# Tokenise stage of an audio tower: matmuls by halves, quarters and 32-row parts of the array, and the softmax chain over two turns

## The chip, the cores and the metric

The kernel runs on one core of one Trainium2 chip. It is written by hand for each engine: TensorE (PE: matmuls; PEld: its weight loads), VectorE (DVE), ScalarE (ACT), GpSimd (POOL) and SyncE (SP, here the queue that issues all DMAs). The engines run side by side and wait for each other only by semaphores. The metric is the device time of one execution in microseconds (us); lower is better.

## The reference

The input is 128 samples of 8192 numbers, read as 2 channels of 4096. Five stages follow one another: tokenise, an attention with L1 distances, routed layers, a causal attention, and a mixture of experts. Only the first concerns the change. Per sample it computes:

```
y = relu(bn(conv1d(x, w1 [16,2,3], stride 1, pad 1)));  y = maxpool(y, 8)      # 16 x 512
y = relu(bn(conv1d(y, w2 [64,16,3], stride 1, pad 1))); y = maxpool(y, 4)      # 64 x 128
q, k, v = Wq y + bq, Wk y + bk, Wv y + bv                                       # 8, 8, 64 x 128
y = gamma * (v softmax(q' k)') + y
y = bn(conv1d(y, w3 [128,64,4], stride 2, pad 1))                               # 128 tokens x 64
```

## The kernel before, in words

`tokenise` (line 113 on) works through 16 groups of 8 samples. The first convolution takes 48 rows of input (three shifted copies, "taps", of 8 samples x 2 channels) against a weight of 128 rows, block by block, so 128 output rows are 8 samples x 16 channels. Its pooled result `h1` is [128, 514]. The second convolution wants, for each pair of samples (g = 0 to 3), 3 taps x 32 rows, so `stack()` (line 201) copies `h1` within SBUF into `taps` [96, 4, 512] by 12 DMAs of 32 rows x 2 KB. Queries and keys of a pair of samples lie on the same 128 partitions: the keys of each sample of the pair are kept in a copy of their own, so that one matmul over all 128 rows gives the energies of both. Weights with two or eight blocks are padded with zeros.

A turn (`run`, line 167) has three groups in flight: the first convolution of group n + 2, the second of n + 1, attention and third convolution of n. It is cut into 12 steps; each engine goes through its own steps in order, and the order within an engine is that of the code. Step 0 to 7: a first-convolution matmul of 512 columns into one of two PSUM banks (L359) and its pooling on VectorE (L261). Step 1 and 2: q and keys (L365, L366, L369); 3: energies (L374); 4: their maximum (L281); 5: exp (L320); 7: normalise (L287) and values (L379, L290); 9: transposes (L391, L331); 10: the sum over values (L399, L294); 11: third convolution (L407, L336). The second convolution (L386, L270) stands at steps 6, 8, 9 and 10. ScalarE writes `h1` (L327) at step 7 and `h2` (L312) at step 0.

SyncE's queue is in program order: in each turn it waits for the last first-convolution matmul, issues the three input loads of the next group but one (L197 to L199), waits for the last pool of the second convolution, and issues `stack()` (L205). An f32 matmul shows in the trace as two instructions ("passes") on PE and two on PEld.

Of the kernel before, what the change touches and what calls it, by code (L numbers as in the profile page):

```python
# [13 lines left out]
P = 128  # L14
# [3 lines left out]
D = 64  # L18
# [93 lines left out]

def tokenise(nc, A, h, PS, early):
# [7 lines left out]
    with ExitStack() as ctx:  # L121
        p = Part(nc, ctx, "tok")
        w1 = p.sb("w1", [P, P])
        w2 = p.sb("w2", [96, P])
        w3 = p.sb("w3", [P, 2, 4, P])
        wq = p.sb("wq", [P, P])
        wk = p.sb("wk", [P, 2, P])
        wv = p.sb("wv", [P, P])
        bqk = p.sb("bqk", [P, 3])
        bv = p.sb("bv", [P, P])  # L130
# [9 lines left out]
        xin = p.sb("xin", [P, 2, LEN])  # L140
        h1raw = p.sb("h1raw", [P, L1_LEN])
# [7 lines left out]
        prob = p.sb("prob", [P, 2 * GP, L2_LEN])  # L149
        probT = p.sb("probT", [P, 2 * GP, L2_LEN])  # L150
        nmax = p.sb("nmax", [P, 2 * GP])
        total = p.sb("total", [P, 2 * GP])
        h3 = p.sb("h3", [P, GP, L2_LEN + 2])
        s = p.sems("weights half_set veps root scale rows folded shift0 shift edges_a edges_b warm "
                   "h1 h2 q_psum k_psum q k e v_psum v nmax exp recip norm pT probT out h3 c3 done taps")
        x_in = [p.sem(f"x_in{j}") for j in range(2)]
        conv1_psum = [p.sem(f"conv1_psum{j}") for j in range(2)]
        pool1 = [p.sem(f"pool1_{j}") for j in range(2)]
        conv2 = [p.sem(f"conv2_{j}") for j in range(2)]
        pool2 = [p.sem(f"pool2_{j}") for j in range(2)]  # L160
        loads = [(w1[:], A.c1_w), (w2[:], A.c2_w), (w3[:], A.c3_w), (wq[:], A.tok_wq), (wk[:], A.tok_wk),
                 (wv[:], A.tok_wv), (bqk[:], A.tok_bqk), (bv[:], A.tok_bv), (gamma[:], A.gamma),
                 (ident[:], A.ident), (cols[:], A.norm_cols)]
        CONV2_AT = (6, 8, 9, 10)
        CH = LEN // 512

        def run(eng, step):


            def turn(n, j, loaded):  # L170
                for k in range(CH + GP):
                    step(n, j, k, loaded)
            turn(-2, 0, 0)
            turn(-1, 1, 0)
            turn(0, 0, 1)
            turn(1, 1, 1)
            with eng.Fori(1, GROUPS // 2 - 1) as i:
                turn(2 * i, 0, i + 1)
                turn(2 * i + 1, 1, i + 1)
            turn(GROUPS - 2, 0, GROUPS // 2)  # L180
            turn(GROUPS - 1, 1, GROUPS // 2)
# [5 lines left out]
        with nc.Block() as block:  # L187
            @block.sync
            def _(sp):
                for dst, src in loads:  # L190
                    sp.dma_start(dst, src).then_inc(s.weights, 16)
                sp.wait_ge(s.edges_a, 1)

                def load(n, j):

                    rows = A.x_rows[bass.ds(n * 16, 16), :]
                    sp.dma_start(xin[0:16, j, 1:LEN], rows[:, 0:LEN - 1]).then_inc(x_in[j], 16)  # L197
                    sp.dma_start(xin[16:32, j, :], rows).then_inc(x_in[j], 16)
                    sp.dma_start(xin[32:48, j, 0:LEN - 1], rows[:, 1:LEN]).then_inc(x_in[j], 16)  # L199

                def stack():

                    for g in range(GP):
                        for tap in range(3):
                            sp.dma_start(taps[32 * tap:32 * tap + 32, g, :], h1[32 * g:32 * g + 32, tap:tap + L1_LEN])\  # L205
                                .then_inc(s.taps, 16)
# [6 lines left out]
                sp.wait_ge(s.h1, 1)  # L213
                stack()
                with sp.Fori(1, GROUPS // 2) as i:
                    for j in range(2):

                        sp.wait_ge(conv1_psum[1], (2 * i + j - 1) * (CH // 2))
# [17 lines left out]
            def _(dve):  # L236
# [18 lines left out]
                def step(n, j, k, loaded):  # L255
                    c, f = n + 2, n + 1
                    if there(c) and k < CH:
                        dve.wait_ge(conv1_psum[k % 2], c * (CH // 2) + k // 2 + 1)
                        if k == 0:
                            dve.wait_ge(s.h1, c)  # L260
# [1691 lines left out]
```

## Time and profile before

| | us |
|---|---|
| median of 3 runs | 6044.15 (6043.51 to 6046.8) |
| the profiled execution | 6046.49 |
| its span, first to last instruction | 6044.8 |
| busy in it: PE, DVE, ACT | 5669.9 (94%), 5331.8 (88%), 5047.9 (84%) |
| tokenise stage, 0 to 429: PE, DVE, ACT busy | 373.0, 221.7, 106.1 |
| the rest, 429 to 6044.8: PE, DVE, ACT busy | 5296.9, 5110.1, 4941.9 |

The busy time is what each engine spent in its own instructions, and their share is a mean over five stages with different limits. The tokenise stage is 7% of the span. TensorE's clock was granted at 0.97 of full speed in it and at 0.99 in the rest.

### The profile page before, as it was taken

The numbers are of one execution on the slowest core, as the hardware profiler recorded it, in microseconds if no ns is written. First come the engines' busy times: TensorE is split into PE (matmuls) and PEld (weight loads), VectorE is DVE, ScalarE is ACT, GpSimd is POOL, SyncE is SP. The second block draws the span as 40 slices with busy tenths as digits, with TensorE's granted clock in tenths as the row PEclk, the third lists the DMA queues.
The fourth block names the chain that finished last, engine by engine and source line by source line (L and its number), as shares of the span: only waits on it lengthen the run. The fifth ranks groups of instructions, "written<-read, shape, count | busy, mean of one in ns | idle before, by whom it ended". The sixth has DMA issues, their size and how long they took to land. (4 is left out here: it accounts for less than half of the span.)

```text
span 6044.8 us, 133940 instructions
## 1 busy us (share of the span) xinstructions
PE 5669.9 (94%) x50978; PEld 2414.6 (40%) x50998; DVE 5331.8 (88%) x9266; ACT 5047.9 (84%) x7359; POOL 216.0 (4%) x210
## 2 busy tenths in 40 slices
PE   8979999999999999999999999999999778998878
PEld 4543333333333333333333333333333356666633
DVE  5549999999999999999999999999999759999877
ACT  2229999999999999999999999999999649999944
POOL 0000000000000000000000000000000020000011
PEclk9989999999999999999999999999999889999989
DMA  5311111111111111111111111111111100000000
GB/s 110 62 31 27 34 32 32 32 33 33 33 33 33 33 33 33 33 33 33 33 33 33 32 33 31 33 33 33 33 33 33 50 0 1 0 0 0 1 11 18
DMA packets 194185, 181.53 MB, mean 30 GB/s; under 512 B 43458, under 2 KB 176802, under 8 KB 184226
## 3 DMA queue, kind: packets, MB, share of 16 engines
q1 hardware_dynamic: 193570, 172.92, 11.6%
q8 instruction: 436, 7.14, 0.5%
q14 instruction: 179, 1.47, 0.1%
HBM read 88.93 MB, written 71.30 MB: 27 GB/s over the span
## 5 line engine op out<-in xcount | busy, mean ns | idle before, releaser
L837 ACT ACTIVATE l_tiles<-l_qs,l_nxh 128x1024 f32<-128x1024 f32 x3584 | 3783.1, 1138 | 286.4 <-PE banks L867 254.1
L867 PE MATMUL banks<-l_tiles,l_window 128*32 128x512 f32 x32768 | 3604.3, 594 | 69.0 <-DVE l_tiles L781 38.5
L781 DVE TENSOR_SCALAR l_tiles<-l_qs,l_xT 128x1024 f32<-128x1024 f32 x4608 | 3188.7, 746 | 126.8 <-PE banks L867 117.5
L867 PEld LDWEIGHTS banks<-l_tiles,l_window 128*32 128x32 f32 x32768 | 1018.0, 110 | 2462.7 <-issue 2235.1
L1345 ACT ACTIVATE ca_pr<-ca_sc,ca_nmax 128x128 f32<-128x128 f32 x1024 | 397.4, 398 | 4.7 <-DVE ca_nmax L1315 4.7
L99 POOL TENSOR_TENSOR l_ln_rstd<-l_ln_var,l_ln_minus_half 128x2 f32<-128x2 f32 x64 | 81.1, 1267 | 4154.9 <-DVE l_ln_var L734 4154.9
L684 DVE SCALAR_TENSOR_TENSOR banks<-banks,l_xterm,l_terms 128x128 f32<-128x128 f32 x768 | 222.3, 349 | 4.4 <-PE banks L867 4.4
L702 DVE TENSOR_TENSOR l_a<-l_a,l_den 128x512 f32<-128x512 f32 x256 | 175.1, 684 | 45.0 <-issue 45.0
L879 PEld LDWEIGHTS banks<-l1w_ident,l_a 128*128 128x128 f32 x1024 | 108.3, 141 | 241.8 <-issue 239.1
L1345 ACT ACTIVATION_READ_ACCUMULATOR ca_pr<-ca_sc,ca_nmax 128x1 f32 x1024 | 202.8, 198 | 0.0
L1410 PE MATMUL banks<-caw_ident,ca_pr 128*128 128x128 f32 x1024 | 140.8, 281 | 60.7 <-DVE ca_pr L1296 60.6
L879 PE MATMUL banks<-l1w_ident,l_a 128*128 128x128 f32 x1024 | 172.6, 286 | 23.4 <-issue 21.5
L261 DVE TENSOR_REDUCE tok_h1raw<-banks 128x64 f32<-128x512 f32 x128 | 86.9, 689 | 113.0 <-PE banks L359 108.7
L802 ACT ACTIVATE l_a<-banks 128x512 f32<-128x512 f32 x256 | 148.9, 582 | 42.8 <-DVE banks L684 42.8
L691 DVE TENSOR_REDUCE l_den<-l_a 128x4 f32<-128x516 f32 x256 | 174.7, 682 | 0.7 <-ACT l_a L802 0.7
L1296 DVE SCALAR_TENSOR_TENSOR ca_pr<-ca_pr,caw_later,ca_tot 128x1024 f32<-128x1024 f32 x128 | 164.5, 1285 | 4.5
L1315 DVE TENSOR_REDUCE ca_nmax<-ca_sc 128x8 f32<-128x1024 f32 x128 | 156.2, 1220 | 4.4
L1312 DVE TENSOR_TENSOR ca_sc<-banks,caw_mask 128x1024 f32<-128x1024 f32 x128 | 155.9, 1218 | 3.4 <-PE banks L1402 2.4
L1458 PE MATMUL banks<-ca_prT,ca_v 128*64 128x128 f32 x2048 | 138.6, 277 | 20.8 <-ACT ca_prT L1368 20.7
L1425 PE MATMUL banks<-ca_xT,caw_wqk 64*128 64x256 f32 x1024 | 149.8, 412 | 7.1 <-DVE ca_k L1318 3.8
L675 DVE TENSOR_TENSOR l_v<-banks,l1w_bv 128x1024 f32<-128x1024 f32 x128 | 154.0, 1203 | 0.0
L811 ACT ACTIVATE l_aS<-banks 128x512 f32<-128x512 f32 x256 | 147.8, 577 | 3.1 <-PE banks L879 3.1
(269 smaller groups left out, 4997.6 us busy)
## 6 DMA issues: line engine op xcount, KB each, us to landing
l_bounce<-l_a SPq DMA_DIRECT2D x1024, 64.0 KB, 2.0
l_eT<-l_bounce SPq DMA_DIRECT2D x256, 256.0 KB, 3.1
tok_taps<-tok_h SPq DMA_DIRECT2D x192, 64.0 KB, 2.0
tok_xin<-in_x_rows_dram SPq DMA_DIRECT2D x32, 255.9 KB, 7.2
tok_xin<-in_x_rows_dram SPq DMA_DIRECT2D x16, 256.0 KB, 6.3
out_dram<-h SPq DMA_DIRECT2D x16, 256.0 KB, 2.6
rtw_wr<-in_rt_wr_dram SPq DMA_DIRECT2D x1, 2064.0 KB
exw_select_f<-in_ex_select_dram SPq DMA_DIRECT2D x1, 1024.0 KB, 6.7
```

Of the source, the lines that this page charges most:

```text
L675: nc.vector.tensor_tensor(v[:, b, :], PS[:, 4 + 2 * b:6 + 2 * b, :].rearrange("p a c -> p (a c)"), bv[:], ALU.add).then_inc(s.v, 1)
L684: nc.vector.scalar_tensor_tensor(out=logits, in0=logits, scalar=xterm[:, bank, c:c + 1], in1=terms[:, c // 2], op0=ALU.subtract, op1=ALU.add)\
L691: nc.vector.tensor_reduce(den[:, slot, :], a[:, slot, :, 0:T + 1], AX.X, ALU.add).then_inc(s.total, 1)
L702: nc.vector.tensor_tensor(e, e, spread(den[:, slot, :], 2, T), ALU.mult).then_inc(s.norm, 1)
L781: nc.vector.tensor_scalar(tiles[:, m, c, :], qs[:, j, :], xT[:, j, 0, key:key + 1], 0.0, ALU.subtract, ALU.max).then_inc(s.tile_vector, 1)
L837: nc.scalar.activation(tiles[:, m, c, :], qs[:, j, :], ACT.Abs, scale=0.5, bias=nxh[:, j, key:key + 1]).then_inc(s.tile_scalar, 1)
L867: mm = nc.tensor.matmul(PS[32 * c:32 * c + 32, bank % 2, :], window[:, hh, BANK_QUADS - 1 - kq:BANK_QUADS - 1 - kq + 32], tiles[:, m, :, h ...
L879: mm = nc.tensor.transpose(PS[:, 2, c * T:(c + 1) * T], a[:, slot, c, 0:T], ident[:])
L1296: nc.vector.scalar_tensor_tensor(out=pr[:, e], in0=pr[:, e], scalar=later[:, 0:1], in1=spread(tot[:, e], 2, TOK), op0=ALU.mult, op1=ALU.mult)\
L1312: nc.vector.tensor_tensor(sc[:, e], PS[:, 2:4, :].rearrange("p a (h t) -> p (a h) t", t=TOK), spread(mask[:], 1, HEADS), ALU.add).then_inc ...
L1315: nc.vector.tensor_reduce(nmax[:, e], sc[:, e], AX.X, ALU.max, negate=True).then_inc(s.nmax, 1)
L1345: last = nc.scalar.activation(pr[:, e, c, :], sc[:, e, c, :], ACT.Exp, bias=nmax[:, e, c:c + 1], accum_out=tot[:, e, c:c + 1])
```

## The change

The input is kept in two halves of length (2048 each) on rows 0 to 47 and 64 to 111; the first convolution is two matmuls of 48 rows, one in each row half of the array, into the two banks. `taps` holds the two samples of a pair in the two row halves, so the second convolution is four matmuls in the four quarters. q and keys are computed into column halves, without the padded copy of the keys. The energies of a sample are a matmul of 32 rows. The third convolution is two matmuls of 64 rows side by side. For this layout `stack()` has 24 DMAs of 16 rows x 2 KB and the input load 6 of 16 rows x 8 KB; the weights come by 24 loads instead of 11. Key and value evictions move from VectorE to ScalarE. The turn is not cut into steps any more, and a fourth group is in flight: transposes, sum over values and third convolution of group n - 1 stand in turn n. SyncE issues `stack()` as soon as `h1` is written, and the input loads behind it. `h2` is kept twice. The core of the diff:

```diff
...
-        taps = p.sb("taps", [96, GP, L1_LEN])
+        taps = p.sb("taps", [P, GP, L1_LEN])
...
-        h2 = p.sb("h2", [P, GP, L2_LEN])
-        q = p.sb("q", [P, GP, L2_LEN])
-        keys = p.sb("keys", [P, GP, 2, L2_LEN])
+        h2 = p.sb("h2", [P, 2, GP, L2_LEN])
+        q = p.sb("q", [P, 2, L2_LEN])
+        keys = p.sb("keys", [P, 2, L2_LEN])
...
+        half = [slice(0, 64), slice(64, 128)]
+        live = [slice(0, 48), slice(64, 112)]
+        loads = [(w1[half[r]], A.c1_w[0:64]) for r in range(2)]
+        for r in range(2):
+            for b in range(2):
+                loads += [(w2[64 * r + 16 * tap:64 * r + 16 * tap + 16, half[b]], A.c2_w[32 * tap:32 * tap + 16, 0:64])
+                          for tap in range(TAPS)]
+        loads += [(bqk[half[r]], A.tok_bqk[0:64]) for r in range(2)]
+        loads += [(w3[:], A.c3_w), (wq[:], A.tok_wq), (wk2[:], A.tok_wk), (wv[:], A.tok_wv),
+                  (bv[:], A.tok_bv[0:1, :].rearrange("o c -> c o")), (gamma[:], A.gamma),
+                  (ident[:], A.ident), (cols[:], A.norm_cols)]
+        CH = HALF_LEN // 512
...
@@ the loads and the copies (SyncE)
-                    sp.dma_start(xin[0:16, j, 1:LEN], rows[:, 0:LEN - 1]).then_inc(x_in[j], 16)
-                    sp.dma_start(xin[16:32, j, :], rows).then_inc(x_in[j], 16)
-                    sp.dma_start(xin[32:48, j, 0:LEN - 1], rows[:, 1:LEN]).then_inc(x_in[j], 16)
+                    for tap in range(TAPS):
+                        for r in range(2):
+                            first, last = HALF_LEN * r + tap - 1, HALF_LEN * (r + 1) + tap - 1
+                            a, b = max(first, 0), min(last, LEN)
+                            sp.dma_start(xin[64 * r + 16 * tap:64 * r + 16 * tap + 16, j, a - first:b - first], rows[:, a:b])\
+                                .then_inc(x_in[j], 16)
...
-                        for tap in range(3):
-                            sp.dma_start(taps[32 * tap:32 * tap + 32, g, :], h1[32 * g:32 * g + 32, tap:tap + L1_LEN])\
-                                .then_inc(s.taps, 16)
+                        for b in range(2):
+                            src = h1[32 * g + 16 * b:32 * g + 16 * b + 16, :]
+                            r = b ^ (g % 2)
+                            for tap in range(TAPS):
+                                sp.dma_start(taps[64 * r + 16 * tap:64 * r + 16 * tap + 16, g, :], src[:, tap:tap + L1_LEN])\
+                                    .then_inc(s.taps, 16)
...
-                        sp.wait_ge(conv1_psum[1], (2 * i + j - 1) * (CH // 2))
-                        load(2 * i + j, j)
-
-                        sp.wait_ge(pool2[1], (2 * i + j - 1) * (GP // 2))
+                        sp.wait_ge(s.h1, 2 * i + j + 1)
                         stack()
+                        load(2 * i + j + 2, j)
...
@@ VectorE
-                nc.vector.memset(xin[:], 0.0).then_inc(s.edges_a, 1)
+                for j in range(2):
+                    nc.vector.memset(xin[0:16, j, 0:1], 0.0).then_inc(s.edges_a, 1)
+                    nc.vector.memset(xin[96:112, j, HALF_LEN - 1:HALF_LEN], 0.0).then_inc(s.edges_a, 1)
...
@@ ScalarE, one turn
+                    if there(m):
+                        act.wait_ge(s.pT, n)
+                        act.wait_ge(s.out, count(n - 1))
                         nc.scalar.activation(probT[:], PS[:, 6:8, :].rearrange("p a (b c) -> p (a b) c", b=GP),
                                              ACT.Copy).then_inc(s.probT, 1)
+                    if there(f):
+                        for r in range(2):
+                            act.wait_ge(pool1[r], (f + 1) * CH)
+                            act.wait_ge(conv2[r], f * 2)
+                        act.wait_ge(s.taps, 16 * TAPS * GROUP * f)
+                        nc.scalar.activation(h1[:, 1:L1_LEN + 1], h1raw[:, 1 - j], ACT.Relu, bias=shift[:, 0:1])\
+                            .then_inc(s.h1, 1)
...
@@ TensorE, one turn
+                    def first_conv(i):
+                        if i == 0:
+                            pe.wait_ge(x_in[j], 16 * 2 * TAPS * (loaded + 1))
+                        for r in range(2):
+                            pe.wait_ge(pool1[r], c * CH + i)
+                        for r in range(2):
+                            nc.tensor.matmul(PS[:, r, :], w1[live[r], :], xin[live[r], j, i * 512:(i + 1) * 512],
+                                             start=True, stop=True).then_inc(conv1[r], 1)
+
+                    def second_conv(i):
+                        for o in range(2):
+                            for r in range(2):
+                                b = r ^ o
+                                mm = nc.tensor.matmul(PS[half[b], 2 + o, :], w2[live[r], half[b]], taps[live[r], 2 * i + o, :],
+                                                      start=True, stop=True)
+                            mm.then_inc(conv2[o], 1)
+
+                    def energy(a):
+                        for g in range(2):
+                            for b in range(2):
+                                rows = slice(64 * a + 32 * b, 64 * a + 32 * b + 32)
+                                at = (2 * a + g) * L2_LEN
+                                mm = nc.tensor.matmul(PS[:, 6 + b, at:at + L2_LEN], q[rows, g, :], keys[rows, g, :],
+                                                      start=True, stop=True)
+                        return mm
...
+                    if there(c):
+                        first_conv(1)
+                    if there(n):
+                        pe.wait_ge(s.h3, n)
+                        pe.wait_ge(s.q, n + 1)
+                        pe.wait_ge(s.k, n + 1)
+                        pe.wait_ge(s.probT, n)
+                        values(0)
+                        energy(0).then_inc(s.e_half, 1)
+                        pe.wait_ge(s.e_half, n + 1)
+                        values(1).then_inc(s.v_psum, 1)
+                        energy(1).then_inc(s.e, 1)
+                    if there(f):
+                        pe.wait_ge(s.taps, 16 * TAPS * GROUP * (f + 1))
+                        for o in range(2):
+                            pe.wait_ge(pool2[o], f * 2)
+                    if there(c):
+                        first_conv(2)
+                    if there(f):
+                        second_conv(0)
+                    if there(m):
+                        pe.wait_ge(s.h3, n)
+                        if there(n):
+                            pe.wait_ge(s.k, n + 1)
+                            pe.wait_ge(s.v, n + 1)
+                        for tap in range(4):
+                            for b in range(2):
+                                mm = nc.tensor.matmul(PS[:, 4 + b, 0:GP * D], w3[half[b], b, tap, :],
+                                                      h3[half[b], :, tap:tap + L2_LEN - 1:2], start=(tap == 0), stop=(tap == 3))
                         mm.then_inc(s.c3, 1)
+                    if there(f):
+                        for o in range(2):
+                            pe.wait_ge(pool2[o], f * 2 + 1)
+                    if there(c):
+                        first_conv(3)
+                    if there(f):
+                        second_conv(1)
```

Not shown in the diff: in one turn TensorE does, in this order, transposes (n - 1), `first_conv(0)` (n + 2), the sum over values (n - 1), q and keys (n), and then what stands above from `first_conv(1)` on. VectorE does the pools of `first_conv(0)`, `h3`, the pools of `first_conv(1)`, the maximum, the pools of `first_conv(2)` and `second_conv(0)`, normalise, and the last pools. ScalarE does `probT`, `h1`, `h2`, q, keys, values, exp and the last eviction.

## Rows read from the trace of the kernel before

**Rows 1.** The page, section 1: busy us (share of the span) x instructions.
```profile
PE 5669.9 (94%) x50978; PEld 2414.6 (40%) x50998; DVE 5331.8 (88%) x9266; ACT 5047.9 (84%) x7359; POOL 216.0 (4%) x210
```
**Rows 2.** Windows, one turn: window, us, busy (x instructions) by engine, PEclk, DMA, GB/s.
```profile
254.70:278.06 23.36, 22.31 (x90) 12.34 (x86) 13.23 (x19) 6.52 (x21) 0.00 (x0) 1.00 0.39 67
```
**Rows 3.** Waits of the stage, 0 to 426: us in total, times, longest.
```profile
PE banks L386 <- DMA tok_taps<-tok_h: 5.6, 1, 5.6
```
**Rows 4.** Timeline of SyncE's queue: start us, us, what, xcount.
```profile
254.70 7.49 SPq L205 DMA_DIRECT2D tok_taps<-tok_h  x12
262.83 0.32 SPq L197 DMA_DIRECT2D tok_xin<-in_x_rows_dram  x1
...
263.81 0.32 SPq L199 DMA_DIRECT2D tok_xin<-in_x_rows_dram  x1
278.06 7.50 SPq L205 DMA_DIRECT2D tok_taps<-tok_h  x12
```
**Rows 5.** Waits of SyncE's queue, 60 to 380.
```profile
SPq L205 <- DVE tok_h2raw L270: 190.1, 14, 15.7
```
**Rows 6.** Single lines, DMA issue: ns min/median/max; below L205 and L199, landing.
```profile
L205 SPq DMA_DIRECT2D tok_taps<-tok_h x192: 507/590/1402, 30.5 to 378.4; - x192
...
DMA to landing us min/median/max: 1.9/2.0/7.4
...
L564 SPq DMA_DIRECT2D l_bounce<-l_a x1024: 517/592/1821, 487.6 to 4778.2; - x171
...
L191 SPq DMA_DIRECT2D tok_wq<-in_tok_wq_dram x1: 432/432/432, 2.2 to 2.2; - x1
...
L191 SPq DMA_DIRECT2D tok_gamma<-in_gamma_dram x1: 432/432/432, 4.5 to 4.5; - x1
...
L199 SPq DMA_DIRECT2D tok_xin<-in_x_rows_dram x16: 315/316/420, 10.3 to 333.7; - x16
...
DMA to landing us min/median/max: 7.0/7.6/13.5
```
**Rows 7.** Timeline of PEld: quarters (64*64), halves (64*128), and what follows these.
```profile
1923.44 0.86 PEld L897 LDWEIGHTS banks<-l_xT,l1w_wq 64*64 64x64 f32 x32
...
5853.21 0.30 PEld L1759 LDWEIGHTS banks<-ex_xT,exw_w 64*128 64x128 f32 x4 [0.17 <-issue]
5854.27 0.11 PEld L1767 LDWEIGHTS banks<-ex_partsT,ex_select 128*128 128x128 bf16 x2 [0.76 <-issue]
```
**Rows 8.** Timeline of a turn: `h1`, transposes, `probT`.
```profile
249.83 0.76 ACT L327 ACTIVATE tok_h<-tok_h1raw,tok_shift 128x512 f32<-128x512 f32 x1
...
251.53 0.86 PEld L391 LDWEIGHTS banks<-tok_ident,tok_prob 128*128 128x128 f32 x8 [0.92 <-DVE tok_prob L287]
...
252.66 1.02 ACT L331 ACTIVATE tok_probT<-banks 128x1024 f32<-128x1024 f32 x1 [2.07 <-PE banks L391]
```
**Rows 9.** Windows around the first copies, columns as above.
```profile
36.00:38.00 2.00, 0.22 (x1) 0.00 (x0) 0.69 (x1) 0.00 (x0) 0.00 (x0) 1.00 1.11 272
...
42.00:44.00 2.00, 2.00 (x3) 0.97 (x4) 0.03 (x1) 0.00 (x0) 0.00 (x0) 0.50 1.15 131
...
48.00:50.00 2.00, 2.00 (x6) 0.94 (x5) 1.41 (x3) 0.00 (x0) 0.00 (x0) 1.00 0.00 0
```
**Rows 10.** Timeline of the stage's start and end.
```profile
5.02 0.43 SPq L191 DMA_DIRECT2D tok_ident<-in_ident_dram  x1
5.50 0.43 SPq L191 DMA_DIRECT2D tok_cols<-in_norm_cols_dram  x1
...
10.32 0.42 SPq L199 DMA_DIRECT2D tok_xin<-in_x_rows_dram  x1
...
30.45 7.58 SPq L205 DMA_DIRECT2D tok_taps<-tok_h  x12
...
371.53 7.47 SPq L205 DMA_DIRECT2D tok_taps<-tok_h  x12
...
425.65 0.69 ACT L336 ACTIVATE h<-banks,tok_shift 128x512 f32<-128x512 f32 x1 [8.15 <-PE banks L407]
```

More of the change, by code:

```diff
@@ L164, in tokenise @@
[L164 to L177, printed above, removed]
+        conv1 = [p.sem(f"conv1_{r}") for r in range(2)]
+        pool1 = [p.sem(f"pool1_{r}") for r in range(2)]
+        conv2 = [p.sem(f"conv2_{o}") for o in range(2)]
@@ L178, in run @@
+        loads += [(w3[:], A.c3_w), (wq[:], A.tok_wq), (wk2[:], A.tok_wk), (wv[:], A.tok_wv),
+                  (bv[:], A.tok_bv[0:1, :].rearrange("o c -> c o")), (gamma[:], A.gamma),
+                  (ident[:], A.ident), (cols[:], A.norm_cols)]
+        CH = HALF_LEN // 512
+        def run(eng, turn):
+            for n in range(-2, 1):
+                turn(n, n % 2, 0 if n < 0 else 1)
+            with eng.Fori(1, GROUPS // 2 - 2) as i:
+                turn(2 * i - 1, 1, i)
                 turn(2 * i, 0, i + 1)
-                turn(2 * i + 1, 1, i + 1)
@@ L180, in run @@
-            turn(GROUPS - 2, 0, GROUPS // 2)
-            turn(GROUPS - 1, 1, GROUPS // 2)
+            for n in range(GROUPS - 5, GROUPS + 1):
+                turn(n, n % 2, n // 2 + 1)
         def there(n):
@@ L337, in step @@
                                              ACT.Identity, bias=shift[:, 2:3]).then_inc(s.done, 1)
-                run(act, step)
+                run(act, turn)
             @block.tensor
@@ L392, in step @@
                                                      ident[:])
                         mm.then_inc(s.pT, 1)
-                    if there(n) and k == 10:
-                        pe.wait_ge(s.probT, n + 1)
-                        pe.wait_ge(s.v, n + 1)
+                    if there(c):
+                        first_conv(0)
+                    if there(m):
+                        pe.wait_ge(s.probT, n)
+                        pe.wait_ge(s.v, n)
+                        pe.wait_ge(s.done, count(n - 1))
@@ L411, in _ @@
-                run(pe, step)
+                                mm = nc.tensor.matmul(PS[half[b], 5, g * P:(g + 1) * P], vT[:, g, half[b]],
+                                                      probT[:, GP * b + g, :], start=True, stop=True)
+                        mm.then_inc(s.out, 1)
+                    if there(n):
+                        pe.wait_ge(s.h2, n + 1)
+                        pe.wait_ge(s.done, count(n - 1))
+                        for which, w in ((0, wq[:, 0:D]), (1, wk[:])):
+                            for a in range(2):
+                                mm = nc.tensor.matmul(PS[half[a], 4, 256 * which:256 * (which + 1)], w,
+                                                      h2n[:, 2 * a:2 * a + 2, :].rearrange("p g t -> p (g t)"),
+                                                      start=True, stop=True)
+                        mm.then_inc(s.qk_psum, 1)
@@ L412, in tokenise @@
+                    if there(f):
+                        for o in range(2):
+                            pe.wait_ge(pool2[o], f * 2 + 1)
+                    if there(c):
+                        first_conv(3)
+                    if there(f):
+                        second_conv(1)
+                run(pe, turn)
         p.end()
```

241 lines of the change are left out of this document (103 added, 138 removed).

## The prediction

> **What bounds the kernel now.** I read the busy times first: TensorE is busy 94% of the span [rows 1], but that is an average over stages, and the change touches only the tokenise stage, whose last instruction ends at 425.65 + 0.69 = 426.3 us [rows 10]. So I cut one steady turn (8 samples) out of that stage: 23.36 us, of which TensorE is busy 22.31, VectorE 13.23, ScalarE 6.52 [rows 2]. In the waits of the whole stage TensorE waits for the tap copies once, 5.6 us at the start [rows 3], and never again, so here TensorE's own work is the bound. Then I read the DMA queue, because the diff rewrites it. SyncE issues the 12 tap copies of a turn in 7.49 us and three input loads from 262.83 on; the next copies start only at 278.06 [rows 4]. SyncE is free for most of the rest, 190.1 us over 14 waits, 13.6 us a turn [rows 5]. The copies are asked for after the last pool of one turn and used in the middle of the next. They cost nothing now because they are issued early, not because they are short.
>
> **The change part by part.** *The matmuls.* Where halves or quarters of the array work at once, the trace has rows. Two 64-row matmuls of 512 columns (four passes, 2048 columns of instructions) take 5854.27 - 5853.21 = 1.06 us with the change of tile shape; 32 passes of 128 columns on quarters (4096 columns) take 0.86, and with the 0.17 of idle at a change of shape 1.03 us [rows 7]. So a `first_conv` pair costs 1.06, a `second_conv` (8 passes of 512) 1.03, the third convolution in halves (16 passes of 256 = 4096 columns) about 1.9. A turn has four, two and one of these: 4.2 + 2.1 + 1.9 = 8.2 us, where a full-array pass of 512 columns for each would be twice the columns. q and keys drop from three full matmuls to two pairs of column halves. TensorE falls well below the 22.31 of [rows 2]; I put it at about 13 us. The energies go to 32-row tiles, which no row shows; their 16 passes of 128 columns are about 1.0 us if two run at once as in 64-row halves, 1.7 if they don't, against about 1.7 now, so 0 to -0.7; I take 1.0. It is off the path worked out below.
>
> VectorE loses two key evictions and one value eviction, so it stays below 13.23; ScalarE gains those three (each at most the 0.76 of a 512-wide one [rows 8]) and stays below 9. Neither is a bound by its work.
>
> *The copies into the taps.* This is the term that decides. `stack()` issues 24 DMAs of 16 rows instead of 12 of 32 rows, for the same bytes. A copy now takes SyncE (7.49 - 0.59)/11 = 0.627 us from start to start, and lands 2.0 us after its issue [rows 4, 6]. Does a 16-row copy cost the queue half, or the same? The trace has no SBUF-to-SBUF copy of 16 rows. Nearest rows: another source in SBUF, `l_bounce<-l_a` with 128 rows of 512 bytes instead of 32 of 2 KB, takes the same 592 against 590 ns; and `gamma`, 128 x 4 bytes, costs 432 ns, just as `wq` of 64 KB. The 16-row input loads take 316 ns, a low end with its own 16 rows [rows 6]. Within one kind of source neither rows nor bytes move the issue time, so I take 0.627 and keep 0.36 (316 ns and a gap of 0.04) as the lower bound. 0.63 is the upper: nothing smaller has cost more.
>
> *What lies beside it, and what no longer does.* The issue of `stack()` moves from the wait on the pools to the wait on `h1`; ScalarE's `h1` needs the second convolution of the last turn done and stands behind `probT`, which stands behind the transposes. PE's wait for the taps stands in front of `first_conv(2)`, so behind it queue both last first convolutions, both second ones, the third one, and the transposes of the next turn. That is a closed ring. From the end of one `h1` write: last copy issued at 23 x 0.627 = 14.4, landed 16.4; `first_conv(2)` 1.06; `second_conv(0)` 1.03; third convolution 1.9; `first_conv(3)` and `second_conv(1)` 2.1; transposes to the start of `probT` 252.66 - 251.53 = 1.13, say 1.2 with the change of shape; `probT` 1.02, `h1` 0.76 and gaps, 1.9 [rows 7, 8]. Sum 25.6 us a turn. What stood in the other half of the turn (out, q, k, values, energies, exp) is done within about 10 us of `h1` and hides behind the copies. The six input loads are behind the copies on the queue: six at (263.81 - 262.83)/2 = 0.49 [rows 4] end at 18, and with the 7.6 us that the last now needs to land [rows 6] they are in at about 25, just ahead of the next `first_conv(0)`. I cost them at nothing; if that cover is gone it is 1 to 2 us a turn.
>
> *The clock.* In this ring TensorE idles from about 6 to 16.4. The one such gap in the trace is that wait of 5.6 us [rows 3]: matmuls are busy 0.22 us of 36 to 38, and when they are back the granted clock at 42 to 44 is 0.50, the 1.2 GHz level; at 48 to 50 it is 1.00, the 2.4 GHz level, again [rows 9]. A gap nearly twice as long in each turn should do the same in each turn. Then the first 6 us of matmuls after the copies run at half: `first_conv(2)` 1.9, `second_conv(0)` 1.9, the third convolution 2.9 instead of 1.9. The ring is 16.4 + 1.9 + 1.9 + 2.9 + 2.1 + 1.2 + 1.9 = 28.3 us.
>
> *Start.* 24 weight loads instead of 11, 13 more at 5.50 - 5.02 = 0.48, are 6.2 us; the memset of the whole input buffer, which held the input loads back, goes. Inputs are then issued from 0.8 + 24 x 0.48 = 12.2, and the last of the first six at 14.5 instead of 10.3: +4.2. The first copies start at 30.45 + 4.2 = 34.6 [rows 10].
>
> *Sum.* 15 intervals lie between the first and the last stack: two short ones of the filling pipeline (22 and 26, without the third convolution, the first also without transposes) and 13 of 28.3, together 416. The last stack starts at 34.6 + 416 = 450.6. From there to the end: landing 16.4; second and third convolutions about 7; pool and `h2` 2.4; q and k with eviction 2.6; values and energies 2.9; maximum, exp and normalise 5.9; transposes, `probT`, out at half clock 5.2; `h3`, third convolution, last eviction 5.9: 48.3 us, where it is 426.3 - 371.53 = 54.8 now. The stage ends at 498.9 instead of 426.3: **+72.6 us**. The profiled execution took 6046.49 us (span 6044.8), 2.3 above the median of 6044.15, less than the error of this sum. 6046.5 + 72.6 = **6119 us**.
>
> A rule of the Trainium skill speaks against this reading. "DMA: Bandwidth & Descriptors", section "Issuing engines are not separate DMA queues", says that the time on the sequencer to start a DMA is usually small beside the DMA itself. By it, halving each copy would leave the stack bounded by bytes that do not change, and the sum would be rival 1. The trace does not bear it out for a row of copies: twelve of them hold SyncE for 7.49 us while each lands in 2.0 [rows 4, 6].
>
> **The rivals.** *1. A 16-row copy costs the queue much less (faster).* At 0.36 us, 23 x 0.267 = 6.1 us go from each of 16 stacks, 98 us: 6021 with the clock still falling, 5975 with it at full, since the gap shrinks to about 4 us. Centre 6000. For it: the 316 ns of the 16-row loads. Against: those read DRAM, and loads of 128 rows from DRAM cost 432 and not eight times that. The point of decision is 0.627 - 72.6/(16 x 23) = 0.43 us an issue with the clock halved, and 0.55 at full clock. *2. In between, about 0.47 us* (the DRAM loads' 432 ns and a gap): 56 us less, 6063 with half clock, 6018 with full. *3. The copies cost what I say, but the clock stays at full*: ring 25.6, 13 x 25.6 = 333 and the two first ones 44, tail 42; the stage ends near 453.6, +27, 6074. Against it are [rows 9]; for it, that this is one gap only. *4. The change does not do what it says:* halves and quarters run one after the other. [rows 7] exclude it for the shapes seen.
>
> **How the numbers follow.** Forecast 0.54; clock at full 0.14; in between 0.12; cheap copies 0.18; 0.02 is left for what I have not seen. The forecast's own range is 6095 to 6145. The range of all goes down to 6010, through the middle of rivals 1 and 2: 6010 to 6145. What a measurement can tell from no change is 0.2%, 12 us. Faster by over that (below 6032): rival 1 and the full-clock end of 2, 0.22. Within: the rest of rival 2 near 6044, 0.08. Slower: 0.70.
>
> **What would show it.** In the changed kernel: 24 tap copies in about 15.0 us (9 if rival 1 holds); PE waiting some 10 us a turn on a DMA, where [rows 3] have one in the whole stage; SyncE waiting for `h1`, some 8 us a turn instead of 13.6; granted clock 0.5 in windows just after the copies land and a mean well under 1.00 in the stage; a period of 28.3 from stack to stack; TensorE busy share of a turn near a half. After the tokenise stage nothing should move: the rest of the span is 5618 us in both. I am wrong if the copies start less than 0.5 us apart, or if something other than the taps releases `first_conv(2)`.

## The result, and the profile after

Before: 6043.83 us (median of 4 runs, 6043.48 to 6046.8). After: 6117.98 us (4 runs, 6116.04 to 6119.68). The ratio is 1.0121, interval 1.0104 to 1.0139: the change makes the kernel 74 us slower. The forecast was 6119. The sum that gave it was not right in every term, though: the stage came out 18.6 us longer than predicted, and the rest of the span, predicted as unchanged, 18.4 us shorter. The two misses cancelled, so that the forecast came within 1 us is luck; with only one of them corrected the sum would still have been in its range, at 6138 or 6101.

From the page of the changed kernel: busy time by engine, then two of the rows that cut the span in 40 slices, then the queue that fetches instructions.

```profile
PE 5585.2 (91%) x51266; PEld 2353.6 (38%) x51286; DVE 5289.8 (86%) x9225; ACT 5070.9 (83%) x7391; POOL 216.1 (4%) x210
...
PE   5556999999999999999999999999999878899878
...
PEclk8777999999999999999999999999999899999989
...
q14 instruction: 36, 0.29, 0.0%
```

TensorE is busy 84.7 us less than in [rows 1] and the kernel is slower. The loss sits in the first four slices, where TensorE is half idle and the granted clock falls to 0.8 and 0.7: the tokenise stage and the start of the next.

SyncE's queue in that stage (start us, us, what, count):

```profile
210.16 15.05 SPq L219 DMA_DIRECT2D tok_taps<-tok_h  x24
...
238.57 15.05 SPq L219 DMA_DIRECT2D tok_taps<-tok_h  x24
253.84 2.89 SPq L209 DMA_DIRECT2D tok_xin<-in_x_rows_dram  x6
268.17 15.06 SPq L219 DMA_DIRECT2D tok_taps<-tok_h  x24
```

24 copies of 16 rows hold the queue for 15.05 us where 12 of 32 rows took 7.49 [rows 4]: 0.629 us from one to the next, where it was 0.627. From stack to stack it is 28.4 and 29.6 us in turn, against 23.36 before. That a copy's start on the queue is "usually small relative to the DMA itself" (the Trainium skill, "DMA: Bandwidth & Descriptors", section "Issuing engines are not separate DMA queues") does not hold for this row of copies. Each lands 1.9 us after its issue, and all 24 take 15.05 us to issue. The measurement decides.

The turn from 238.57 to 268.17, as a timeline (in square brackets: idle before, and what ended it):

```profile
238.57 15.05 SPq L219 DMA_DIRECT2D tok_taps<-tok_h  x24
...
240.22 1.13 PE L394 MATMUL banks<-tok_xin,tok_w 48*128 48x512 f32 x4
...
243.47 0.71 PE L410 MATMUL banks<-tok_keys,tok_q 32*128 32x128 f32 x8
...
255.42 2.08 PE L394 MATMUL banks<-tok_xin,tok_w 48*128 48x512 f32 x4 [11.24 <-DMA tok_taps<-tok_h]
257.43 1.98 PE L401 MATMUL banks<-tok_taps,tok_w 48*64 48x512 f32 x8
...
259.35 3.78 PE L472 MATMUL banks<-tok_h,tok_w 64*128 64x256 f32 x16
...
262.92 1.42 PE L394 MATMUL banks<-tok_xin,tok_w 48*128 48x512 f32 x4
...
264.27 1.09 PE L401 MATMUL banks<-tok_taps,tok_w 48*64 48x512 f32 x8
...
265.29 1.09 PE L422 MATMUL banks<-tok_ident,tok_prob 128*128 128x128 f32 x8
...
266.50 1.02 ACT L333 ACTIVATE tok_probT<-banks 128x1024 f32<-128x1024 f32 x1 [2.54 <-PE banks L422]
267.42 0.72 ACT L340 ACTIVATE tok_h<-tok_h1raw,tok_shift 128x512 f32<-128x512 f32 x1
```

This is the ring of the prediction, member by member: copies issued and landed 16.85 us (predicted 16.4), `first_conv(2)` 2.01 (1.9), `second_conv(0)` 1.92 (1.9), third convolution 3.57 (2.9), the other two convolutions 2.37 (2.1), transposes to `probT` 1.21 (1.2), `probT` and `h1` 1.67 (1.9). The sum is 29.60 us against 28.3. The next interval has 28.4 us, so the mean is 29.0. Between 244.2, where the energies end, and 255.4 TensorE has nothing to do.

The windows of the same turn (window, us, busy by engine, granted clock, DMA share, GB/s):

```profile
246.00:248.00 2.00, 0.00 (x0) 0.00 (x0) 0.00 (x0) 2.00 (x13) 0.00 (x0) 0.66 0.23 52
...
256.00:258.00 2.00, 2.00 (x8) 0.30 (x8) 0.50 (x1) 0.00 (x0) 0.00 (x0) 0.50 1.03 143
...
260.00:262.00 2.00, 2.00 (x12) 1.61 (x10) 1.97 (x4) 0.00 (x0) 0.00 (x0) 0.50 0.00 0
...
264.00:266.00 2.00, 2.00 (x16) 0.92 (x15) 1.62 (x3) 0.00 (x0) 0.00 (x0) 1.00 0.00 0
```

The granted clock drops to the 1.2 GHz level while TensorE is idle and is back at 2.4 GHz from about 263.7 on, 8 us after the matmuls resume; in the turn before it took 6. The same four passes of `first_conv` take 2.08 us at the 1.2 GHz level (255.42) and 1.13 at 2.4 GHz (240.22).

Waits of the changed kernel, 60 to 430 (us in total, times, longest):

```profile
PE banks L394 <- DMA tok_taps<-tok_h: 143.2, 13, 11.3
```

11 us a turn on the tap copies, where the whole stage of the kernel before had one such wait of 5.6 [rows 3]. On SyncE's queue the wait has changed hands, from the pools [rows 5] to `h1`, with 136.0 us over 13 turns:

```profile
SPq L219 <- ACT tok_h L340: 136.0, 13, 11.0
```

The last instruction of the stage ends at 517.5 us and not at 426.3 [rows 10]: +91.2.

```profile
516.84 0.69 ACT L366 ACTIVATE h<-banks,tok_shift 128x512 f32<-128x512 f32 x1 [6.40 <-PE banks L472]
...
L636 SPq DMA_DIRECT2D l_bounce<-l_a x1024: 517/593/1937, 579.9 to 4850.5; - x171
```

Then something is given back. The `l_bounce` copies of the L1 attention run from 579.9 to 4850.5 us (4270.6) where they ran from 487.6 to 4778.2 (4290.6) [rows 6]. In the trace of before, two engines stood still in this part 29 times each without a wait that the profile can name ("issue"):

```profile
DVE l_a L702 <- issue: 45.0, 29, 1.7
...
PE banks L879 <- issue: 21.5, 29, 1.0
```

The changed kernel has neither. VectorE's go with the instruction packets of queue q14, 179 before and 36 after, so I read them as waits for the next instruction; for TensorE's no queue shows such a step (q8: 436 and 438 packets), and that they are of the same kind is argued.

### The profile page after: what moved, and what is told of

The parts are those of the page before. It is cut to its first block and busy times, and to the rows that moved or that the text cites. A ratio compares the mean times of both kernels' runs of the same rounds, so it can differ in the third digit from the quotient of the medians.

```text
span 6117.6 us, 134979 instructions
## 1 busy us (share of the span) xinstructions
PE 5585.2 (91%) x51266; PEld 2353.6 (38%) x51286; DVE 5289.8 (86%) x9225; ACT 5070.9 (83%) x7391; POOL 216.1 (4%) x210
## 5 line engine op out<-in xcount | busy, mean ns | idle before, releaser
L394 PE MATMUL banks<-tok_xin,tok_w 48*128 48x512 f32 x256 | 97.1, 842 | 181.3 <-DMA tok_taps<-tok_h 166.9
L1530 PE MATMUL banks<-ca_prT,ca_v 128*64 128x128 f32 x2048 | 138.9, 278 | 21.2 <-ACT ca_prT L1440 21.1
```

## The experiments

Ratios are to the kernel before, measured beside each kernel. Its median was then 6027 to 6036 us, less than the 6043.8 above; more on that under the last two experiments. The period is from one stack of copies to the next in the middle of the stage; the stage's length is the end of its last instruction (426.3 us before, 517.5 after).

One thing bears on all ratios below. Every kernel that has the change's code takes 4266 to 4271 us from first to last bounce in its trace, and the kernel before 4290.6. Some 20 us of what such a kernel gains in its trace therefore have nothing to do with the tokenise stage. What a variant does there is told by its period and its stage's length.

**The change once more.**

> The changed kernel once more, as the yardstick of this call, with its profile on the same chip as the other three: ratio to the kernel before 1.012, tokenise stage ending near 517 us, periods 28.4 and 29.6.

6116.21 us, ratio 1.0133 (1.0117 to 1.0148), periods of 28.5 and 29.5, the stage 519.5 us long, the L1 attention again 4269.6 us from first to last bounce. Both observations repeat.

**Number of copies or their size?** Two kernels with the change's order and 12 copies a turn. The first issues 12 copies of 16 rows, so that half of the second convolution's input is left out. The second issues 12 of 32 rows: all bytes, but not in the places that the quarters read.

```diff
-                    for g in range(GP):
+                    for g in range(2):
                         for b in range(2):
```

> The changed kernel, but stack() issues only the 12 copies of the first two pairs (16 rows each); the other two pairs' taps stay at the zeros written once at the start, so half of the second convolution's input is left out. All matmuls, pools and waits stay. Theory (the number of issues sets the turn): 12 issues at 0.627 us from start to start, last copy landed 8.9 us after h1 instead of 16.4; the gap on TensorE falls from 11 to about 3 us, its clock stays at 1.00, and the period falls from 28.4 to 29.6 now to 18 to 19.5. Total 6118 - 13 x 10.3 - 3 x 7.5 = about 5960 (5945 to 5985), below the kernel before. Rival (the softmax chain spread over two turns is a ring of its own that is nearly as long): period stays above 23 and the total above 6030.

```diff
-                        for b in range(2):
...
+                        for tap in range(TAPS):
+                            sp.dma_start(taps[32 * tap:32 * tap + 32, g, :], h1[32 * g:32 * g + 32, tap:tap + L1_LEN])\
```

> The same with the 12 copies of 32 rows of the kernel before (all bytes are moved, as in the changed kernel, in half the issues); they land in rows 0 to 95 of the taps, where the matmuls read other rows in part, so the layout is left out and the values are not the convolution's. Theory (issues, not bytes or rows): the copies again start 0.627 us apart, last one landed at 8.9 us, and time equal to the run with 12 copies of 16 rows within 0.1% (about 5960). Rival (bytes moved set the stack): this run stays near 6118 while the one with half of the bytes is faster; a milder form, issue time by rows, would put 32-row copies clearly above the 16-row ones.

SyncE's queue with 16 rows, then with 32:

```profile
202.04 7.46 SPq L219 DMA_DIRECT2D tok_taps<-tok_h  x12
222.98 7.47 SPq L219 DMA_DIRECT2D tok_taps<-tok_h  x12
```

```profile
204.15 7.49 SPq L216 DMA_DIRECT2D tok_taps<-tok_h  x12
226.36 7.49 SPq L216 DMA_DIRECT2D tok_taps<-tok_h  x12
```

5985.84 us (ratio 0.9935, 0.9918 to 0.9952) and 5992.42 (0.9942, 0.9926 to 0.9959). Twice the rows and bytes cost 6.6 us in all, within the noise (the intervals overlap). Twice the copies is the step from 5985.84 to 6116.21 us, 130 us (119 by the ratios, 0.9935 and 1.0133); in the traces the stage ends at 389.5 and at 517.5, 128 us apart. Of these 16 stacks x 12 x 0.627 = 120 us are the queue; the rest is not told apart. So the number of issues decides, and with half of them the rest of the change is a gain: a stage of 389.5 us against 426.3. But the period was 20.7 to 22.2, 21.2 in the mean, where 18 to 19.5 was expected. The wait left was 3.7 us, and even after that the first matmuls ran at half clock, in the kernel with 16 rows:

```profile
211.33 2.08 PE L395 MATMUL banks<-tok_xin,tok_w 48*128 48x512 f32 x4 [3.68 <-DMA tok_taps<-tok_h]
```

**The same copies where the queue has room.** The kernel before, each of its copies cut into two of 16 rows.

```diff
                         for tap in range(3):
-                            sp.dma_start(taps[32 * tap:32 * tap + 32, g, :], h1[32 * g:32 * g + 32, tap:tap + L1_LEN])\
+                            for b in range(2):
+                                sp.dma_start(taps[32 * tap + 16 * b:32 * tap + 16 * b + 16, g, :],
+                                             h1[32 * g + 16 * b:32 * g + 16 * b + 16, tap:tap + L1_LEN])\
```

> The kernel before with only this part of the change: its 12 tap copies of 32 rows cut into 24 of 16 rows, same result, same bytes. Theory (the price depends on the cover): SyncE issues for 15 us instead of 7.5 and the last copy lands 16.4 us after the first issue; the first second-convolution matmul comes 15.2 us after it (231.33 to 246.5), so about 1.3 us a turn and 7 us at the start become visible: 6044 + 16 x 1.3 + 7 = about 6072 (6050 to 6090). Rival (24 copies cost the same 7.5 us a turn wherever they stand): 6044 + 16 x 7.5 = 6164.

```profile
200.00 15.07 SPq L206 DMA_DIRECT2D tok_taps<-tok_h  x24
223.85 15.07 SPq L206 DMA_DIRECT2D tok_taps<-tok_h  x24
```

6050.58 us, ratio 1.0038 (1.0024 to 1.0053): +24 us. The queue is busy for the same 15.07 us, the period grows only from 23.37 to 23.9 (1.3 a turn was expected), and the clock stays at 1.00. In the traces the stage is 20.5 us longer (446.8), against 91.2 with the change: 13 of them in the filling intervals, 7 in the 13 steady ones. So the 24 copies alone cost less than a quarter of what the stage lost. The rest needs the new order, which starts them at `h1` and waits for them in front of nearly everything.

**What the clock costs.** Matmuls without a use, put in the gap, keep TensorE busy and change nothing else: 10 and 13 of 512 columns in the changed kernel.

```diff
                         energy(1).then_inc(s.e, 1)
+                        for _ in range(13):
+                            nc.tensor.matmul(PS[:, 4, :], wv[:], h2n.rearrange("p g t -> p (g t)"), start=True, stop=True)
```

> The changed kernel with ten matmuls more per turn (512 columns, full array, into the q and key bank after it has been read, results unused) right before TensorE's wait for the taps: 8.5 us of work in a gap of 11 us. Theory (part of the turn's price is the clock): the granted clock stays at 1.00 in steady turns, first_conv(2), second_conv(0) and the third convolution after the copies run at full speed and the period falls by about 2.7 to 3.4 us from 29.0, total about 6118 - 15 x 2.8 = 6076 (6068 to 6092). Rival (behind the copies VectorE's pools set the pace, so the clock costs nothing): within 5 us of 6118. Rival 2 (the extra matmuls delay the taps' matmuls): above 6118.

> The changed kernel with 13 instead of 10 such matmuls, 11.1 us, so that the whole wait for the 24 copies is filled. With ten, periods alternated between 25.7 and 28.9. Theory: all steady periods 25.6 to 26.2 at clock 1.00, the tokenise stage 35 to 40 us shorter than in the change run in this call, total 35 to 40 us below it. Rival (the alternation comes from something else than the clock, the inputs say): it stays, and the total is within 5 us of the run with ten.

With ten, 6100.68 us (1.0124, 1.0107 to 1.0141; the change itself was not measured beside it), a miss: 6068 to 6092 was expected. Its periods are 25.7 and 28.9 in turn, since a wait of 2.5 us was left. Two such waits in a row: after the one that ends at 219.64 the matmuls keep full speed (`second_conv(0)` 1.09 us), after the one at 245.35 they fall to half (1.98). With thirteen, 6080.76 us (1.0072, 1.0058 to 1.0085), 35.5 below the change measured beside it. Queue and window of the latter:

```profile
202.47 15.05 SPq L219 DMA_DIRECT2D tok_taps<-tok_h  x24
228.22 15.06 SPq L219 DMA_DIRECT2D tok_taps<-tok_h  x24
```

```profile
180.00:300.00 120.00, 118.47 (x590) 56.97 (x590) 47.33 (x71) 32.99 (x109) 0.00 (x0) 1.00 0.35 63
```

At full clock the ring is 25.8 us, constant; the prediction had worked out 25.6. The clock is 3.2 of the changed kernel's 29.0 us. Its alternation goes with it: the third convolution takes 3.05 or 3.78 us, as the clock comes back sooner or later, and with the gap filled both differences are gone. Useless work made the kernel 0.6% faster.

**The order with 12 copies and the old second convolution.** The changed kernel, but with the taps and the padded 96x128 second convolution of before; then the same with four matmuls in the gap.

```diff
-                            for r in range(2):
-                                b = r ^ o
-                                mm = nc.tensor.matmul(PS[half[b], 2 + o, :], w2[live[r], half[b]], taps[live[r], 2 * i + o, :],
...
+                            nc.tensor.matmul(PS[:, 2 + o, :], w2[:], taps[:, 2 * i + o, :], start=True, stop=True)\
```

> The changed kernel with one part undone: taps [96, 4, 512], 12 copies of 32 rows, and the second convolution as four matmuls of the padded 96 x 128 weight. Everything else of the change stays (halves for the first and third convolution, q and keys, 32-row energies, the chain over two turns, inputs behind the copies). Same result. Theory: copies landed 8.9 us after h1, TensorE keeps its clock, second convolution 3.4 us a turn instead of 2.1: ring 8.9 + 1.1 + 1.8 + 1.9 + 1.1 + 1.8 + 1.2 + 1.9 = 19.7 us, against 23.4 before and 29.0 after. Total about 6118 - 13 x 9.3 - 3 x 7.5 - 6 (11 weight loads fewer) = 5970 (5950 to 5990). So the other parts of the change are worth some 70 us, and the new taps cost them twice over. Rival (the loss sits in the new order of the turn, not in the taps): 6060 or more.

> The run with the old taps (12 copies, padded second convolution) plus four full-array matmuls of 512 columns (results unused) in front of TensorE's wait for the taps: 3.4 us of work in the 3.7 us gap after which its clock was granted at 0.50. Theory (the missing part of that run's gain is the clock, which fell even after this short gap): clock 1.00 in the steady turns, period from 24.0 to about 20, total lower than the run without them by 15 x 3.5 to 4 = 50 to 60 us, ratio to the kernel before about 0.988. Rival (four extra matmuls are a net cost, the pools set the pace behind the taps): no faster than the run without them, 0.998.

Timeline of the first of the two:

```profile
208.41 2.08 PE L387 MATMUL banks<-tok_xin,tok_w 48*128 48x512 f32 x4 [3.71 <-DMA tok_taps<-tok_h]
210.42 3.78 PE L392 MATMUL banks<-tok_taps,tok_w 96*128 96x512 f32 x4
```

6024.19 us (0.9978, 0.9969 to 0.9987), period 24.0 where 19.7 was expected: a miss, of the same kind as with the 12 copies above. Its stage, 431.7 us, is even 5.4 us longer than that of the kernel before; the total is lower in the trace only by the L1 attention. I had taken a gap of 3.7 us as harmless to the clock. With the four matmuls: 5966.44 us (0.9885, 0.987 to 0.99), as expected, the period 19.8, the clock 1.00 and the stage 371.4 us. The half clock behind the short gap costs 4.2 us a turn, more than the gap's own length.

**Waiting in two steps.** The changed kernel with all 24 copies. The third convolution, which needs no tap, is moved ahead of the wait, and the wait is split: the first 12 copies ahead of `first_conv(2)` and `second_conv(0)`, the other 12 ahead of the last two. Then the same on the kernel with the old taps.

```diff
-                        pe.wait_ge(s.taps, 16 * TAPS * GROUP * (f + 1))
...
+                        pe.wait_ge(s.taps, 16 * TAPS * GP * (f + 1))
...
+                        second_conv(0)
+                    if there(f):
+                        pe.wait_ge(s.taps2, 16 * TAPS * GP * (f + 1))
```

> The changed kernel with all 24 copies, but TensorE waits for them in two steps: the third convolution goes ahead of the taps, first_conv(2) and second_conv(0) wait only for the 12 copies that second_conv(0) reads, first_conv(3) and second_conv(1) for the other 12. Same result. Theory (the ring is copies plus what queues behind the wait): from h1, last copy landed 16.4, then only first_conv(3), second_conv(1) 2.1, transposes 1.2, probT and h1 1.9: 21.6 us a turn, or 22.5 if the clock falls in the 5 us gap, against 29.0. Total 6118 - 13 x 7 - 5 = about 6022 (6005 to 6040), a little below the kernel before. Rival (the copies' issue alone is the turn, what stands behind the wait is hidden): no more than 1% of the stage, above 6105.

> Both together: old taps and second convolution (12 copies of 32 rows) and the wait in two steps with the third convolution ahead of it. Same result. Theory: the copies land at 8.9, by when TensorE has done the third convolution; then first_conv(3), second_conv(1) 2.9, transposes 1.2, probT and h1 1.9, but now second_conv(0) and the pools (about 2.7 on VectorE after the sixth copy at 5.1) count too: 16 to 18 us a turn, total 5925 to 5950. Rival (another ring, the inputs that land about 18 us after h1, sets the turn): period 18.5 to 19.5 and no more than 10 us better than the run with the old taps alone.

With 24 copies: 6045.93 us (1.0014, 1.0005 to 1.0024). The order alone takes 1.2% off the change and brings the total back near the kernel before, though not the stage: 448.4 us, 22 longer than before and 69 shorter than with the change. The total of 6005 to 6040 and the period of 21.5 to 22.5 that were expected are missed; the period is 24.5, since a wait of about 5 us and the half clock behind it stay:

```profile
222.44 2.08 PE L395 MATMUL banks<-tok_xin,tok_w 48*128 48x512 f32 x4 [4.92 <-DMA tok_taps<-tok_h]
```

With the old taps and 12 copies: **5931.8 us, ratio 0.9828 (0.9815 to 0.9842)**, 1.7% below the kernel before and 3% below the change. The stage is 332.5 us, 94 shorter than before; in the trace, the L1 attention gives 24 us on top. Its queue and window:

```profile
190.45 7.49 SPq L213 DMA_DIRECT2D tok_taps<-tok_h  x12
207.92 7.49 SPq L213 DMA_DIRECT2D tok_taps<-tok_h  x12
```

```profile
180.00:300.00 120.00, 106.26 (x652) 59.12 (x648) 72.89 (x107) 50.04 (x160) 0.00 (x0) 1.00 0.44 84
```

The period is 17.4 us, no wait for a tap copy is left, the clock is 1.00, and TensorE is 89% busy. Against the same kernel with one wait (24.0) that is 6.5 us a turn: 4.2 are the clock, as the dummy matmuls showed, and 2.3 the opened ring.

**The 20 us given back in the L1 attention.** Two theories, one for each of the two groups of waits. First, the kernel before with 18 one-column memsets on VectorE, as many instructions as the change adds ahead of VectorE's loop. Second, the kernel before with 166 one-column matmuls on TensorE, about what the change adds to TensorE's code ahead of its loop (an estimate from the order of its instructions).

```diff
+                for i in range(18):
+                    nc.vector.memset(junk[:, i:i + 1], 0.0)
```

> The kernel before with 18 memsets of one column on VectorE between the weight folding and the first pool, where VectorE idles 6.8 us for the inputs. They do nothing but move VectorE's later code on by 18 instructions, the amount by which the change moves it. Theory (the 20 us that the change gave back after the tokenise stage are VectorE's instruction fetch in the loop of the next stage, 45.0 us of waits for issue, 29 times): these waits vanish, the instruction queue's packets fall from 179 to about 36, the L1 attention takes about 4270 instead of 4290 us, and the total falls by 17 to 20 us, ratio 0.997. Rival (the 20 us come from the state in which the tokenise stage leaves the memory, the clock or the queues): ratio 1.000.

```diff
                 pe.wait_ge(s.edges_b, 2)
+                for _ in range(166):
+                    nc.tensor.matmul(PS[:, 4, 0:1], w1[:], ident[:, 0:1], start=True, stop=True)
```

> The kernel before with 166 one-column matmuls on TensorE behind the folding, some 332 instructions (a load and a multiplication each), about what the change adds to TensorE's code ahead of the L1 attention's loop. Nothing else is changed; the matmuls themselves may put the stage's start off by up to 10 us. Theory A, the 20 us that the L1 attention gained are TensorE's own waits for its next instruction at the transposes of a (29 of them, 21.5 us), set by where its loop lies in its code: the L1 attention from first to last bounce takes about 4270 us and not 4291, and these waits are gone. Rival B, they hang on something else than TensorE's place in its code (the kernel before with 24 copies, whose TensorE code is the same as before, already had only 13.4 us of them): 4291 and 21 us of waits stay.

The kernel with the memsets: 6040.92 us (1.0008, 0.9999 to 1.0017), where 0.997 was expected. Its waits and its line of bounces:

```profile
PE banks L882 <- issue: 23.0, 29, 1.5
```

```profile
L567 SPq DMA_DIRECT2D l_bounce<-l_a x1024: 517/592/1902, 488.3 to 4779.7; - x171
```

VectorE's wait is gone (q14 has 34 packets), TensorE's is not, and the L1 attention still takes 4291.4 us: the first theory falls. The kernel with the matmuls, waits and line of bounces:

```profile
DVE l_a L704 <- issue: 43.7, 29, 1.8
```

```profile
L566 SPq DMA_DIRECT2D l_bounce<-l_a x1024: 517/592/1910, 550.7 to 4819.5; - x171
```

Now VectorE's 43.7 us are there (q14: 180 packets) and TensorE's are gone, and the L1 attention takes 4268.8 us, 21.8 less than before. Its total of 6086.5 us (1.0088, 1.0071 to 1.0105) is higher only because the tokenise stage ended 62 us later: the 166 matmuls took 71 us where I had allowed 10:

```profile
14.16 70.98 PE L353 MATMUL banks<-tok_ident,tok_w 128*128 128x1 f32 x332 [1.71 <-DVE tok_w L253]
```

They are 332 passes and as many weight loads, twice the instructions that I had counted, so the experiment moves TensorE's code but not by what the change does. So the gain is TensorE's: 29 waits at one line of its loop, 21.5 us, and whether they occur goes with the code in front. All three kernels with TensorE's code as before have them (the kernel before 21.5 us, with 24 copies 13.4, with the memsets 23.0), and none of the ten others, the changed kernel with its variants and the one with the 166 matmuls, has them at this line. The time at which the L1 attention starts does not decide it: its first bounce is at 508.1 us in the kernel before with 24 copies, which has the waits, and at 511.0 in the changed kernel with two waits, which has none. VectorE's 45 us were hidden. The Trainium skill ("Runtime: NRT & Kernel Launch", section "Instruction fetch mechanics") calls the cost of crossing a block of instructions mostly hidden. If these waits are such crossings, that agrees with VectorE here, and not with TensorE, where it cost 0.74 us each time.

What stays open: the size of this wait seems to vary. The kernel before with 24 copies has the same TensorE code and only 13.4 us of it, with 4274.8 us in the L1 attention, and the kernel with the memsets ran between 6033 and 6049 us. This may be why the kernel before took 6027 to 6036 us beside the experiments and 6044 at first, but the profile shows one execution each, so that is argued and not shown. Nor did I find which place in the code decides.

## Why the prediction was right, and where it was not

*What bounds the kernel, and the copies.* Right. The copies had cost nothing because they were issued early. Their issue time did not change with the rows: 15.05 us for 24 (rival 1 had 9). The two kernels with 12 copies show the same from the other side. Rivals 1 and 2 fall.

*The closed ring.* Right in its members and their order; two of them were undersized most. The third convolution took 3.05 to 3.78 us for 2.9: I had let the clock come back 6 us after the copies, and it took 6 to 8. The landing was 16.85 for 16.4. Together the 13 steady intervals were 28.95 and not 28.3 us: +8.5 us. Off this path, the energies took twice 0.71 = 1.4 us where the prediction had 1.0.

*The filling intervals.* The step that failed most inside the stage: 22 and 26 us predicted, 27.5 and 30.0 measured, +9.5. The 26 is about the ring of 28.3 less the third convolution, the 22 about the ring of 25.6 at full clock less third convolution and transposes. In both intervals all four groups of convolutions took the 2.0 us that they take at half clock, and without the third one between them the next waited 1.4 us for a pool. In the first of the two the granted clock reads 1.00 all the same, which stays open; in the second it reads 0.50.

*Start and tail.* First stack at 36.7 for 34.6, +2.1: the first convolution starts at 21.7, 2.9 us later than before (+4.2 predicted), but from there to the copies it is 15.0 us where it was 11.6, as each pair takes 2.08 us and then waits 1.44 for a pool. The prediction had taken this part as unchanged. From the last stack to the end 46.9 for 48.3, -1.4. With the two above: +18.7 of the 18.6 us by which +72.6 was too small.

*The clock.* Right that a gap of 11 us drops it in each turn (rival 3 falls), and its price in the ring, 28.3 - 25.6 = 2.7 us, was measured at 3.2. What I did not see is that a gap of 3.7 us would be followed by half clock too, and one of 2.5 us in every second turn. It decided nothing in the prediction, but made my expectations for the kernels with 12 copies and for the ten matmuls in the gap miss.

*"The rest of the span is 5618 us in both."* Wrong, and by as much as the stage: -18.4 us. I had no row in view for it, though the waits of the L1 attention in the kernel before have 29 of 0.74 us on TensorE that no other engine explains. An edit that changes the number of instructions in one stage moves the code of all later ones.

*What was to show it.* Met: 24 copies in 15.0 us, 11 us of waiting a turn, clock 0.5 behind the copies, VectorE and ScalarE below 13.2 and 9 (10.9 and 7.4). Input loads stayed hidden behind the copies. Missed: TensorE's busy share was 17.9 of 29.6 us, 60% and not near a half, since half clock stretches its work. SyncE waited 10.5 us a turn for `h1` and not 8. The period was 29.0 and not 28.3.

## What to carry to other kernels

Count the DMAs that an edit issues before counting what it computes: splitting 12 copies into 24 cost 7.5 us of queue time a turn, while the quarters for which it was done save the second convolution 1.8 us (twice 1.09 for 1.98 us). Look at what is queued behind a wait: work that does not need the awaited data goes ahead of it, and the wait is cut to what each consumer needs. That was worth 4.5 us a turn with 24 copies and 6.5 with 12. Only both together, the old copies and the new order of waits, turned a loss of 1.2% into a gain of 1.7%. When parts of a total cancel, only a comparison of each stage with its own sum shows it.

## What the runs showed that I had not expected

- After a wait of 3.7 us, in turns that were otherwise busy, TensorE ran at the 1.2 GHz level: 24.0 us a turn, against 19.8 at full clock with four useless matmuls in the same gap. Waits of 2.5 us were followed by it in every second turn.
- 29 waits of 0.74 us at one TensorE instruction of the L1 attention's loop come and go with the code in front of it: 4290.6 against 4268.8 us for that part, with nothing changed in it.
- 166 matmuls of one column, 332 passes, took 71.0 us, 0.21 us a pass with its weight load, where the eight passes of the transposes with 128 columns take 1.09 us, 0.14 each. Why is open.
